# A four-stage graph network on one core: the second part written out tick by tick, its stages in a new order

### What is the reference?

```python
x = _layernorm(x + _L0_gnn_ref(x, adj, adj, ...gates..., 5), axis=-1)
x = _layernorm(x + _L1_gnn_ref(x, adj, L1_gnn_W, L1_gnn_a_src, L1_gnn_a_dst), axis=-1)
x = _layernorm(x + _L2_gnn_ref(x, adj, adj, L2_gnn_weight_1), axis=-1)
x = _layernorm(x + _L3_gnn_ref(x, L3_gnn_a, adj, adj), axis=-1)
```

```python
e = (x @ a_i)[:, :, None] + (x @ a_j)[:, None, :]
e = (e - mean(e)) * rsqrt(var(e) + eps) * adj + adj
e = leaky(e); alpha = softmax(e, axis=1); h = sigmoid(alpha @ x)
```

### What was edited?

`ticks` has no loop any more: all 16 ticks and the further ones that drain the pipeline are written out with constant graph numbers. The stage lists of all four engines are laid out anew. On TensorE the boundary of the tick moves and three stages change places with their neighbours. On VectorE the third layer norm's normalise comes ahead of the last residual, the second norm comes earlier, and `column_terms`, the last probabilities and `edge_scores` close the tick. On ScalarE `elu_exp` closes the tick ahead of `elu_relu`, and `sigmoid` follows the first exponentials. The `carry` memsets go, except the one in the first norm of the first part.

```diff
--- before.py
+++ after.py
@@ -132,7 +132,7 @@
         a_src_dst = keep[:, KEEP["a_src"][0]:KEEP["a_dst"][1]]
         bias_z, bias_r, bias_h = sb("bias_z", [1]), sb("bias_r", [1]), sb("bias_h", [1])
         minus_half = sb("minus_half", [NT])
-        carrier = sb("carrier", [12])
+        carrier = sb("carrier", [1])
         BY_SCALAR = (3,)
         stats = [sb(f"stats{i}", [NT, 6]) for i in range(4)]
         moments = [sb(f"moments{i}", [NT, 2]) for i in range(4)]
@@ -259,17 +259,11 @@
             def tick(t, odd):
                 for stage, lag, *args in order:
                     b = t - lag
-                    if not isinstance(b, int) or 0 <= b < B:
+                    if 0 <= b < B:
                         turn[0] = (odd + lag) % 2
                         stage(b, *args)
             deepest = max(lag for stage, lag, *args in order)
-            first = deepest + 3 + (B - deepest - 3) % 2
-            for t in range(first):
-                tick(t, t % 2)
-            with eng.Fori(first, B, 2) as t:
-                tick(t, first % 2)
-                tick(t + 1, (first + 1) % 2)
-            for t in range(B, B + deepest):
+            for t in range(B + deepest):
                 tick(t, t % 2)
 
         block = ctx.enter_context(nc.Block())
@@ -554,10 +548,10 @@
                                   start=(j == 0), stop=(j == NT - 1))
                 last.then_inc(gathered_ready, 1)
 
-            ticks(pe, ((x2_turn, 4), (adj_square, 2), (x1_turn, 1), (pair_means, 5), (pair_row, 5),
-                   (pair_sums, 5), (weigh, 4), (prob_turns, 2), (prob_turn_2, 2), (twice, 4),
-                   (prob_turn_3, 2), (project, 1), (attend, 2, 0), (attend, 2, 1),
-                   (attend, 2, 2), (near_row, 1), (attend, 2, 3), (gather, 5), (once, 3)))
+            ticks(pe, ((prob_turns, 2), (prob_turn_2, 2), (twice, 4), (prob_turn_3, 2), (project, 1),
+                   (attend, 2, 0), (attend, 2, 1), (near_row, 1), (attend, 2, 2), (attend, 2, 3),
+                   (gather, 5), (once, 3), (pair_means, 4), (x2_turn, 3), (pair_row, 4),
+                   (adj_square, 1), (x1_turn, 0), (pair_sums, 4), (weigh, 3)))
 
 
         @block.scalar
@@ -725,13 +719,13 @@
                 wait(act, x4pre_ready, b + 1)
                 nc.scalar.activation(sgN[:, :, :], tiles(C0), ACT.Tanh, scale=0.25).then_inc(tanh_ready, 1)
 
-            ticks(act, ((elu_relu, 2), (sigmoid, 5), (elu_exp, 2), (line_exps, 1, 0), (u_cols, 3),
-                   (line_exps, 1, 1), (x2_cols, 3), (line_exps, 1, 2), (line_exps, 1, 3),
-                   (normed, 4, 0), (normed, 4, 1), (g_rows, 3), (x1_cols, 0), (normed, 4, 2),
-                   (normed, 4, 3), (prob_cols, 1, 0), (prob_cols, 1, 1), (prob_cols, 1, 2),
-                   (edge_exp, 4, 0), (prob_cols, 1, 3), (edge_exp, 4, 1), (edge_exp, 4, 2),
-                   (edge_exp, 4, 3), (adj2_rows, 1), (projected, 0), (shares, 4),
-                   (normalise, 5, 3), (x2_high, 2)))
+            ticks(act, ((elu_relu, 2), (line_exps, 1, 0), (sigmoid, 5), (line_exps, 1, 1), (u_cols, 3),
+                   (x2_cols, 3), (line_exps, 1, 2), (line_exps, 1, 3), (normed, 4, 0),
+                   (normed, 4, 1), (x1_cols, 0), (g_rows, 3), (normed, 4, 2), (normed, 4, 3),
+                   (prob_cols, 1, 0), (prob_cols, 1, 1), (prob_cols, 1, 2), (edge_exp, 4, 0),
+                   (edge_exp, 4, 1), (prob_cols, 1, 3), (projected, 0), (edge_exp, 4, 2),
+                   (edge_exp, 4, 3), (shares, 4), (normalise, 5, 3), (adj2_rows, 1),
+                   (x2_high, 2), (elu_exp, 1)))
 
 
         @block.vector
@@ -827,7 +821,8 @@
 
             def row_moments(b, i):
                 wait(dve, norm_chain[i], 2 * b + 1)
-                carry(i)
+                if not isinstance(b, int):
+                    carry(0)
                 for t in range(NT):
                     last = nc.vector.bn_aggr(moments[i][:, t, :], stats[i][:, t, :])
                 last.then_inc(norm_chain[i], 1)
@@ -957,7 +952,6 @@
             def scores(b):
 
                 wait(dve, near_ready, b + 1)
-                carry(5)
                 for t in range(NT):
                     last = nc.vector.tensor_tensor_reduce(state[:, t, :], A2[:, :], mask[:, t, :], 1.0, MASKED,
                                                           ALU.add, ALU.max, row_max[:, t:t + 1])
@@ -1030,7 +1024,6 @@
                 wait(dve, norm_done[2], b + 1)
                 wait(dve, p_ready, b)
                 wait(dve, pair_means_ready, b)
-                carry((11, 10)[q])
                 for t in range(NT):
                     last = nc.vector.tensor_tensor_reduce(product[:, q, t, :], of_graph(x3N)[:, t, :],
                             (a_i_row, a_j_row)[q][:, :], 1.0, 0.0, ALU.mult, ALU.add, pq_cols[:, t, q:q + 1])
@@ -1048,7 +1041,6 @@
             def edge_scores(b, j):
 
                 wait(dve, normed_ready, b * NT + j + 1)
-                carry(6 + j)
                 nc.vector.tensor_tensor_reduce(edge[:, j, :], scaled[:, j % 2], adjT[:, j, :], 1.0, -3.0e38,
                                                ALU.mult, ALU.max, col_max[:,
                                                        j:j + 1]).then_inc(edge_scores_ready, 1)
@@ -1076,17 +1068,17 @@
                 wait(dve, norm_done[3], b)
                 tt(x4pre[:, :, :], sgN[:, :, :], of_graph(x3N)[:, :, :], ALU.add).then_inc(x4pre_ready, 1)
 
-            ticks(dve, ((moments_of, 5, 3), (column_terms, 4), (probabilities, 1, 2), (probabilities, 1, 3),
-                   (last_group, 1, 4), (edge_scores, 4, 0), (last_group, 2, 6),
-                   (edge_scores, 4, 1), (elu_residual, 2), (last_group, 1, 5),
-                   (edge_scores, 4, 2), (edge_scores, 4, 3), (leaky, 4, 0), (column_shifts, 4),
-                   (leaky, 4, 1), (leaky, 4, 2), (leaky, 4, 3), (moments_of, 2, 1),
-                   (last_group, 0, 0), (column_inverse, 4), (row_inverse, 1), (moments_of, 3, 2),
-                   (centres, 5, 3), (normalise, 2, 1), (scores, 0), (shifts, 0),
-                   (sigmoid_residual, 4), (normalise, 3, 2), (pair_terms, 3, 0),
-                   (last_group, 0, 1), (pair_terms, 3, 1), (probabilities, 0, 0),
-                   (pair_spread, 3), (last_group, 0, 2), (probabilities, 0, 1),
-                   (last_group, 0, 3), (pair_variance, 3)))
+            ticks(dve, ((leaky, 4, 0), (column_shifts, 4), (leaky, 4, 1), (moments_of, 2, 1),
+                   (last_group, 0, 0), (leaky, 4, 2), (leaky, 4, 3), (normalise, 2, 1),
+                   (row_inverse, 1), (centres, 5, 3), (column_inverse, 4), (moments_of, 3, 2),
+                   (scores, 0), (shifts, 0), (normalise, 3, 2), (pair_terms, 3, 0),
+                   (last_group, 0, 1), (pair_terms, 3, 1), (sigmoid_residual, 4),
+                   (probabilities, 0, 0), (pair_spread, 3), (last_group, 0, 2),
+                   (probabilities, 0, 1), (pair_variance, 3), (moments_of, 4, 3),
+                   (column_terms, 3), (probabilities, 0, 2), (probabilities, 0, 3),
+                   (last_group, 0, 3), (edge_scores, 3, 0), (last_group, 0, 4),
+                   (edge_scores, 3, 1), (last_group, 1, 6), (elu_residual, 1),
+                   (edge_scores, 3, 2), (last_group, 0, 5), (edge_scores, 3, 3)))
 
 
         @block.gpsimd
@@ -1111,7 +1103,7 @@
             with pool.Fori(0, B, 1) as b:
                 root(b, 0)
 
-            ticks(pool, ((root, 3, 2), (pair_root, 3), (root, 1, 1), (root, 4, 3), (x2_low, 1)))
+            ticks(pool, ((root, 4, 3), (root, 1, 1), (root, 2, 2), (x2_low, 1), (pair_root, 2)))
 
 
 def kernel(x, adj, L0_gnn_w3_w, L0_gnn_w3_b, L0_gnn_u3_w, L0_gnn_u3_b, L0_gnn_w4_w, L0_gnn_w4_b, L0_gnn_w5_w,
```

### Where does the old version spend its time?

One profiled execution on the slowest core, in us unless ns is written; L12 is line 12 of the kernel. 1 busy time (PEld: TensorE's weight loads), 2 busy tenths in 40 slices (PEclk: granted clock), 3 DMA queues, 4 the chain that ended last, 5 costly groups with the idle time before them and its releaser, 6 DMA issues.

```text
span 1022.0 us, 16898 instructions
## 1 busy us (share of the span) xinstructions
PE 934.6 (91%) x5206; PEld 794.7 (78%) x5206; DVE 836.6 (82%) x2671; ACT 694.8 (68%) x1351; POOL 93.4 (9%) x100
## 2 busy tenths in 40 slices
PE   4999999999999999999996999999998989899762
PEld 3888888888888888888884588888887888788652
DVE  4788888888888888888886668999987969798753
ACT  3666666666666666666663668899986969788434
POOL 0000000000000000000000011211121111121110
PEclk9999999999999999999997999999998989999985
DMA  8000000000010000100000000000000000000000
GB/s 334 1 0 0 0 21 21 0 1 0 10 31 0 0 0 10 41 1 0 0 0 10 11 22 12 21 22 22 22 21 21 21 19 23 1 32 12 11 12 21
DMA packets 8552, 20.68 MB, mean 20 GB/s; under 512 B 944, under 2 KB 944, under 8 KB 7984
## 3 DMA queue, kind: packets, MB, share of 16 engines
q1 hardware_dynamic: 8496, 20.06, 5.3%
HBM read 11.67 MB, written 4.19 MB: 16 GB/s over the span
## 4 chain that ended last, share of the span: by engine, by line
PE 75%; DVE 13%; issue 8%; ACT 3%; DMA 1%; DVEq 0%; POOL 0%; POOLq 0%; SPq 0%; ACTq 0%
PE bank L336 7%; PE bank L337 7%; PE bank L339 7%; PE bank L553 6%; PE bank L368 5%; PE bank L370 5%; PE bank L369 5%; PE bank L522 5%; PE bank L482 5%; PE bank L331 4%; PE bank L329 4%; PE bank L330 4%; PE bank L344 3%; PE bank L457 3%; DVE work L864 2%
## 5 line engine op out<-in xcount | busy, mean ns | idle before, releaser
L336 PE MATMUL bank<-adjT_hi,hN 128*128 128x512 f32 x384 | 152.8, 398 | 11.9 <-DVE adjT_lo L744 11.2
L337 PE MATMUL bank<-adjT_lo,hN 128*128 128x512 f32 x384 | 151.2, 394 | 0.0
L1098 POOL TENSOR_TENSOR rstd<-var_eps,minus_half 128x4 f32<-128x4 f32 x64 | 64.6, 1016 | 774.4 <-DVE var_eps L839 765.2
L595 ACT ACTIVATE work<-bank,bias_r 128x512 f32<-128x512 f32 x80 | 55.2, 690 | 109.3 <-PE bank L370 109.3
L339 PE MATMUL bank<-adjT_hi,hN 128*128 128x512 f32 x384 | 103.5, 391 | 0.0
L336 PEld LDWEIGHTS bank<-adjT_hi,hN 128*128 128x128 f32 x384 | 73.2, 191 | 27.5 <-issue 12.2
L566 ACT ACTIVATE mT_hi<-bank 128x512 fp32r<-128x512 f32 x80 | 48.0, 599 | 57.7 <-PE bank L339 57.7
L337 PEld LDWEIGHTS bank<-adjT_lo,hN 128*128 128x128 f32 x384 | 73.3, 191 | 14.9
L339 PEld LDWEIGHTS bank<-adjT_hi,hN 128*128 128x128 f32 x384 | 72.6, 189 | 15.3
L553 PE MATMUL bank<-yN,edge 128*128 128x128 f32 x512 | 66.0, 292 | 19.1 <-ACT yN L720 19.1
L553 PEld LDWEIGHTS bank<-yN,edge 128*128 128x128 f32 x512 | 64.3, 208 | 19.6 <-ACT yN L720 19.6
(11 more groups left out here) (163 smaller groups left out, 2356.7 us busy)
## 6 DMA issues: line engine op xcount, KB each, us to landing
state<-x_tr SPq DMA_DIRECT2D x16, 256.0 KB, 2.8
x1N<-x_all SPq DMA_DIRECT2D x16, 256.0 KB, 2.3
out<-x_all SPq DMA_DIRECT2D x16, 256.0 KB, 2.0
x_all<-x_nat SPq DMA_DIRECT2D x3, 1024.0 KB, 14.7
adjT<-adj_tr SPq DMA_DIRECT2D x2, 512.0 KB, 5.7
edge<-adj_nat SPq DMA_DIRECT2D x1, 1024.0 KB, 10.9
x_all<-x_nat SPq DMA_DIRECT2D x1, 768.0 KB, 9.1
work<-temp_pack SPq DMA_DIRECT2D x1, 512.0 KB, 8.9
```

What stands on the lines that cost most here:

```text
L336: mm(psum, xN_hi[:, j, :], aT_hi[:, j, :], start=(j == 0), stop=False)
L337: mm(psum, xN_hi[:, j, :], aT_lo[:, j, :], start=False, stop=False)
L1098: nc.gpsimd.tensor_tensor(rstd[i][:, :], var_eps[i][:, :], minus_half[:, :], ALU.pow).then_inc(rstd_ready[i], 1)
```

### How long did it take before?

| | before |
|---|---|
| median of 3 runs | 1021.08 us (1017.89 to 1023.52) |
| the profiled execution, its own time | 1023.81 us |
| span of the profile | 1022.0 us |
| TensorE matmul busy | 934.6 us (91%) |
| VectorE busy | 836.6 us (82%) |
| ScalarE busy | 694.8 us (68%) |
| GpSimd busy | 93.4 us (9%) |
| mean granted TensorE clock | 0.965 |

### What happened to the run time?

Run time went down by 2.6%.

The changed kernel takes 993.79 us (992.1 to 995.5) against 1020.84 us (1017.89 to 1023.52): ratio 0.9736, 95% interval 0.9704 to 0.9768. It is faster, by 27 us.

The account below looks back on a forecast made before the run. The prediction took TensorE to bound the second part's ticks, with VectorE close behind. From 1021 us it took off 18 us for loop pauses and 9 us for the new order, giving 994 us, range 984 to 1007.

Parts of the forecast that it names:

- 18 us for pauses of the loop: Second part's loop: three stretches of one tick each need 30 us instead of 24; writing ticks out saves 18 us.
- 9 us for a better order in every full tick: Second part: residual moved behind the pair terms lets VectorE start its chain to the probabilities earlier, saving 9 us.
- The branch back at the end of the loop body: Second part's loop: this branch was read as the cause of the 30 us ticks; removing it saves 18 us.
- The rival of the prediction, a pause in every written-out tick: Code arrives late in any long body: eight formerly looped ticks cost 48 instead of 18 us, 1051 us; slower 0.05.
- The memsets bring nearly nothing: Memsets in the ticks: short and overlapped, so removing them was claimed to gain nearly nothing.
- 0.7 us in 13 full ticks: Second part's full ticks: of TensorE's 0.97 us idle per tick, the new order gains 0.7 us, 9 us in all.
- TensorE bounds it, with VectorE close behind: Second part's tick of 24.00 us: TensorE is busy 23.03 us and sets the bound, VectorE is busy 22.54 us.
- Start and tail are chains of latency and keep their number of ticks: zero: Start and tail of the kernel: latency chains with unchanged number of ticks, so a gain of zero.

### Why was the prediction right, and where its steps were not?

The prediction was 994 us and the kernel takes 993.8 us. Its sum had two terms, 18 us for pauses of the loop and 9 us for a better order in every full tick. The main cause of the gain is the first one, and it is shown: writing out the loop brings about 21 of the 27 us. The second is smaller than predicted, 4 to 6 us, and sits elsewhere.

**The loop's pauses.** The main cause of the measured outcome is that the code of VectorE's loop of two ticks was brought in at each of its three passes and VectorE stood still meanwhile. The profiles lose 29.6 us from before to after, and 21.4 us of these lie in the eleven full ticks, 18.15 of them in three ticks of 30.30, 30.36 and 29.01 us. With the ticks only written out, in the old order and with the old memsets, the kernel takes 999.35 us and its full ticks 258.1 us, as in the changed kernel. With VectorE's ticks alone written out it takes 1002.19 us. The prediction's 18 us (three times 30 less 24) was right to 0.2 us for the pauses; the written-out ticks are shorter besides, 23.4 us where looped ones took 23.8, which gives nearly all of the other 3.3 us.

One pause, read in the kernel before. VectorE waits 3 us with no releaser and then 1.2 us more, while a burst of four transfers of code comes in (762 to 771 us). From the tanh to TensorE's next turns of the probabilities the chain takes 13.7 us, where it takes 9.7 us in the next tick. TensorE stands still for 4.1 us of this, and the granted clock is low afterwards: 0.58 on average from 772 to 778 us, close to the lower of its two levels (1.2 of 2.4 GHz is 0.5). The other 2.5 of the 6.5 us are lost in matmuls there: 32 matmuls of the Chebyshev product (`gN,adj2T`) fill 4.80 us of the chain instead of 3.57, and 12 turns of the probabilities 2.82 us instead of 1.53. In the busy time by stretches, the column behind POOL is the granted clock (PEclk):

```profile
766.00:772.00 6.00, 1.87 (x9) 1.34 (x8) 3.35 (x18) 1.44 (x3) 0.00 (x0) 0.85 0.01 3
772.00:778.00 6.00, 6.00 (x33) 6.00 (x33) 5.82 (x19) 4.66 (x11) 0.00 (x0) 0.58 0.00 0
...
796.00:802.00 6.00, 5.84 (x45) 5.26 (x44) 5.78 (x26) 5.40 (x11) 0.00 (x0) 1.00 0.00 0
```

**"The branch back at the end of the loop body".** The prediction took the branch back for the cause of a pause. This step named the mechanism too narrowly. A branch back does not cost a pause by itself: with 33 one-column memsets ahead of VectorE's second part, and loop, order and memsets otherwise as before, the pauses and the transfers of code beside them vanish and the kernel takes 1004.35 us (ratio 0.9856, 0.9807 to 0.9906). The reverse shows it too, with smaller pauses. In the new order with the loop put back there is no pause (997.54 us), and with 95 memsets ahead of it pauses of 2.3 to 2.4 us come back, with five transfers of code in a pass. So the place of the loop body in the code decides whether it is fetched again. The first of the three pauses stands at the entry of the loop, where no branch back has been taken yet. The Trainium skill, page "Runtime: NRT & Kernel Launch", section "Instruction fetch mechanics", says that a taken branch whose target is outside the two pages held makes the engine wait for a fetch; the traces agree that fetches and pauses come together at the two branches back, but the pause at the entry is not told by that rule. The same section gives most engines a memory of 32 KiB, refilled in blocks of 16 KiB. The transfers beside these pauses are 8 KB each (five are 0.04 MB), so the size of a block is another here, and no run shows how much is held, nor the rule by which a place is good or bad.

**The rival of the prediction, a pause in every written-out tick** because code arrives late in any long body, would have made 1051 us. It is ruled out: the full ticks of the kernels written out on all engines are 23.0 to 23.8 us long. Straight code too is brought in by such transfers (21 of 8 KB behind 580 us in the changed kernel), but nothing waits long for them: between 640 and 930 us no VectorE instruction of the changed kernel has idle time over 0.45 us with no releaser, where the kernel before has four (2.99, 1.23, 2.97 and 3.10 us).

**"The memsets bring nearly nothing".** Right, for the ten of them in a tick: 999.35 us with them and 999.48 us without them, in the old order written out.

**"0.7 us in 13 full ticks" for the new order.** The prediction expected VectorE to start its chain to the probabilities earlier in each full tick and TensorE to give up most of its idle time, 9 us in all. This step failed. A full tick takes 23.4 us in the old order written out and in the new one (258.1 and 257.8 us for eleven). The idle time of TensorE, 0.97 us in 24, was not had. The likely reason, read from the traces and not tested by a run, is that VectorE is nearly as full: in a tick of 23.4 us it is busy 22.6 us after the change, as TensorE is. After the change the chain of waits in two full ticks runs through VectorE and GpSimd's root and no longer through TensorE; this is its summary, from 729 to 775 us:

```profile
by line: DVE state L956 10.8%; DVE state L977 10.5%; DVE stats L819 10.3%; DVE edge L1044 9.7%; POOL rstd L1090 6.0%; issue 6.0%; DVE edge L1059 5.6%; DVE product L1028 5.4%; DVE moments L827 5.1%; DVE work L859 4.9%; DVE s_max L966 3.9%; D
```

and in the old order, written out, the same stretch goes mostly through TensorE:

```profile
by line: PE bank L516 15.5%; PE bank L476 15.1%; PE bank L547 14.6%; PE bank L502 8.0%; PE bank L451 7.6%; PE bank L504 7.5%; DVE work L858 5.9%; DVE product L1029 5.7%; issue 4.0%; PE bank L446 3.9%; DVE state L977 2.7%; ACT sgN L720 2.6%;
```

"TensorE bounds it, with VectorE close behind" was thus right before the change, and the words "close behind" were the warning that the estimate did not heed: the new order takes one engine off the chain and puts the other on it, at the same 23.4 us.

**"Start and tail are chains of latency and keep their number of ticks: zero."** The ticks are as many, but the tail is shorter: the four draining ticks take 87.9 us instead of 94.3. That is where the gain of the order is. In the drain VectorE has time to spare and waits for the tanh of the residual, 21.9 us in four waits before and 12.6 us in three after. With the residual behind the normalise and the pair terms, this work, which does not need the tanh, runs during the wait. The mechanism that the prediction named is the right one, in the wrong ticks. With this one swap in the old order, written out and without the ticks' memsets, the drain falls from 95.3 to 88.9 us; the other traces have 93.7 to 95.2 us in the old order and 86.6 to 87.9 us in the new one. The kernel's time falls from 999.48 to 994.95 us, though by their ratios to the kernel before (0.9778 and 0.9760) only 2 us are left, and the intervals overlap. So the swap makes most of the order's gain in the drain, and what the other changes of order add is within the spread. The 9 us of the prediction's second term measured 4 to 6 us (999.35 less 993.79 us, or 0.9777 less 0.9736 of 1021 us), and the 18 us of the first 21 us by the traces. That the sum came within 0.2 us is luck: the first term is too small by about as much as the second is too large.

Not settled: why the same number of transfers costs 6.5 us in the old order and 2.3 us in the new one. The runs show that VectorE's idle time is shorter (1.83 us against 2.99 and 1.23 us), that TensorE stands still for 2.25 us instead of 4.13 us, and that its clock stays up in one of two stretches looked at; which stage follows the gap, and how much TensorE has to do meanwhile, was not varied.

### What carries over to other kernels?

When equal ticks of a loop take 24 and 30 us by turns, put the idle time with no releaser beside the DMA view's instruction transfers: if they come in bursts at each pass, write the loop out on that one engine, or move its code a little, and time again. An order of stages that moved a wait off TensorE's chain gained nothing in the steady tick here, where a second engine was as full as the first (22.2 against 22.2 us busy in 23); look for its gain in the ticks that fill and drain the pipeline. And since moving code by 33 instructions was worth 13 us here by the medians (1017.53 to 1004.35 us, timed together) and 20 us in the full ticks of the traces, a small edit to a kernel with a long loop has to be compared tick by tick before its gain is put down to what it was meant to do.

### What did the hardware show?

- VectorE's loop pauses depended on 33 instructions of padding: three ticks of 29 to 30 us with the body at instruction 1115 of the engine's stream, none with the same body, 285 instructions, at instruction 1148 (counted in the compiled code).
- The loops of TensorE, ScalarE and GpSimd cost almost nothing in the old order: with these left in place and only VectorE's written out, the full ticks take 258.21 us against 258.10 us with all written out.
- A loop body that is not fetched again cost about 0.3 us in a tick of 23.4 us (23.7 us in the new order looped).
- Ten one-column memsets in a tick, 0.06 us each in the timeline, hide behind their neighbours on VectorE: the full ticks take 258.10 us with them and 257.87 us without them, in the old order written out.
- Code came in transfers of two sizes: 8 KB on the queue beside VectorE's pauses (36 transfers, 0.29 MB, in the kernel before) and 16 KB on another (20 transfers, 0.33 MB).
